# Moving the causal layer's value projection and five weight announcements between two blocks of an expert layer

**Profile.** The page is one execution under the profiler, slowest core; times in us unless marked ns, Lnnn a source line. Parts: engine busy times, 40 slices in busy tenths (PEclk is TensorE's granted clock), DMA queues, the critical chain, the costliest instruction groups (busy, mean ns, idle before and its releaser), DMA issues. The chain is left out here.

```text
span 1835.6 us, 27630 instructions
## 1 busy us (share of the span) xinstructions
PE 1633.0 (89%) x8770; PEld 1115.5 (61%) x8770; DVE 1230.1 (67%) x2197; ACT 742.1 (40%) x1964; POOL 920.1 (50%) x799
## 2 busy tenths in 40 slices
PE   5999977999999999999999996799999389978880
PEld 3677744555555555555555563599998367655780
DVE  5598768777778777777777734566665766655433
ACT  3100102444444444444444442466665166632220
POOL 0377747777788877777778550133332000000636
PEclk9999987999999999999999997599999599978895
DMA  6434344122221222122221004544443610000343
GB/s 197 132 69 94 72 118 117 42 78 78 78 78 41 74 78 70 57 72 78 78 78 38 10 11 160 206 144 129 139 140 89 181 26 0 0 26 15 119 112 107
DMA packets 91472, 157.41 MB, mean 86 GB/s; under 512 B 45841, under 2 KB 70645, under 8 KB 88077
## 3 DMA queue, kind: packets, MB, share of 16 engines
q1 hardware_dynamic: 84301, 138.86, 25.6%
q0 software_dynamic: 7040, 16.92, 3.4%
HBM read 125.31 MB, written 28.48 MB: 84 GB/s over the span
## 5 line engine op out<-in xcount | busy, mean ns | idle before, releaser
L897 ACT ACTIVATE R<-banks 128x400 f32<-128x400 f32 x768 | 326.6, 510 | 318.2 <-PE banks L931 317.4
L713 DVE TENSOR_REDUCE PM<-banks 128x2 f32<-128x964 f32 x320 | 360.9, 1133 | 137.5 <-PE banks L690 137.5
L751 POOL TENSOR_TENSOR EA<-EA,R 128x400 f32<-128x400 f32 x288 | 306.6, 1064 | 119.0 <-ACT R L897 105.6
L931 PE MATMUL banks<-QS,KH 128*128 128x400 f32 x768 | 288.9, 376 | 2.5 <-DMA QB<-ML 2.5
L931 PE MATMUL banks<-QB,KB 128*128 128x400 f32 x768 | 265.6, 346 | 0.0
L731 DVE TENSOR_TENSOR banks<-banks,R 128x400 f32<-128x400 f32 x320 | 183.8, 574 | 27.9 <-ACT R L897 26.7
L540 POOL TENSOR_TENSOR arena<-arena 96x400 f32<-96x400 f32 x128 | 141.3, 1123 | 116.6 <-DVE arena L515 116.4
L941 PE MATMUL banks<-R,KV 128*64 128x400 f32 x960 | 187.5, 512 | 0.0
L931 PEld LDWEIGHTS banks<-QS,KH 128*128 128x128 f32 x768 | 145.2, 189 | 54.5 <-issue 38.4
L690 PE MATMUL banks<-KH,QS 64*128 64x482 f32 x320 | 160.5, 502 | 17.2 <-DVE PM L713 7.7
L690 PEld LDWEIGHTS banks<-KH,QS 64*128 64x128 f32 x320 | 60.7, 190 | 160.6 <-DVE PM L713 86.6
(11 more groups left out here) (287 smaller groups left out, 3251.2 us busy)
## 6 DMA issues: line engine op xcount, KB each, us to landing
arena<-in_ctx_T SPq DMA_DIRECT2D x16, 1444.0 KB
m_stage_d<-in_m_down SPq DMA_DIRECT2D x32, 672.0 KB
QS<-queries SPq DMA_DIRECT2D x16, 800.0 KB, 6.6
m_up<-in_m_up SPq DMA_DIRECT2D x8, 1392.0 KB, 13.0
queries<-q_out_h SPq DMA_DIRECT2D x64, 100.0 KB, 2.4
queries<-q_out_l SPq DMA_DIRECT2D x64, 100.0 KB, 2.4
QB<-queries SPq DMA_DIRECT2D x16, 400.0 KB, 8.2
arena<-recips SPq DMA_DIRECT2D x32, 200.0 KB
```

What stands on the lines that cost most here:

```text
L713: nc.vector.tensor_reduce(PM[:, 2 * i:2 * i + n], banks[:, k:k + n, 0:KW], AX.X, ALU.max).then_inc(red_done, 1)
L751: nc.gpsimd.tensor_tensor(out, first, tile_of(n, 1), ALU.add).then_inc(odd_sum, 1)
L897: nc.scalar.activation(tile_of(n, o), psum[ring_bank(score_tile(b, n, o))][:, 0:CH], ACT.Exp).then_inc(exp_done, 1)
L931: last = nc.tensor.matmul(out, lhs[r][:, keys], heads[:, o], start=lhs is KH, stop=lhs is KB)
```

**Timings so far.**

| | before |
|---|---|
| time, median of 3 runs | 1830.09 us (1828.99 to 1832.86) |
| profiled execution, its own time | 1837.43 us |
| span of that execution in the trace | 1835.6 us |
| TensorE busy | 1633.0 us, 89% |
| ScalarE busy | 742.1 us, 40% |
| VectorE busy | 1230.1 us, 67% |
| mean granted TensorE clock | 0.931 of full speed |
| router's block, last work to first work of the next block | 1124.1 to 1173.1 us |
| experts' block | 1173.1 to about 1445.2 us |

**Task.**

```python
x = x + _L0_xattn_ref(_layernorm(x), ctx_512, ...)
x = x + _L0_ffn_ref(_layernorm(x), router_w, Wg, Wu, Wd)     # 8 experts, 2 for each token
x = x + _L1_xattn_ref(_layernorm(x), ctx_512, Wq, Wkv_expand, Wout)
x = x + _L1_ffn_ref(_layernorm(x), ...)

def _L0_ffn_ref(x, router_w, Wg, Wu, Wd):
    top_vals, top_idx = jax.lax.top_k(xf @ router_w.T, 2)
    top_w = jax.nn.softmax(top_vals, axis=-1)
    for e in range(8):
        h = _silu(xf @ Wg[e].T) * (xf @ Wu[e].T)
        out = out + combine[:, e:e + 1] * (h @ Wd[e].T)

def _L1_xattn_ref(q, latent_kv, Wq, Wkv_expand, Wout):
    kv = latent_kv @ Wkv_expand.T          # needs no output of the layers before
    k, v = jnp.split(kv, 2, axis=-1)
    ...                                    # causal softmax attention, 16 heads
```

**Patch.** The value projection goes from the router's block to the end of the experts' block, behind the last tile's down projection; the copies out of PSUM go with it. The buffers of the latents live through both blocks. The sync engine announces the five early experts at the end of its program of the router's block, and only experts 5 to 7 in the experts' block.

```diff
--- before.py
+++ after.py
@@ -1461,14 +1461,14 @@
 def gated_moe(core, dram, X, ident, normed, results, causal):
 
     nc = core.nc
-    KEYS_FIRST, VALUES_FIRST = 5, 9
+    KEYS_FIRST = 5
     with ExitStack() as ctx:
         weights = GatedWeights(core, ctx, dram)
         rows = GatedRows(core, ctx)
+        latents = CausalLatents(core, ctx, dram)
         with ExitStack() as stage:
             d = Dispatch(core, ctx, stage, dram, "m0_", X, ident, E0, TOK0, False, normed,
                          (weights.rows, None, weights.places))
-            latents = CausalLatents(core, stage, dram)
             with nc.Block() as block:
 
                 @block.sync
@@ -1482,6 +1482,8 @@
                         weights.load_up(sp, e)
                     sp.wait_ge(d.experts_known, 1)
                     weights.load_down(sp, d.tile_expert, 0)
+                    for e in range(weights.EARLY):
+                        weights.announce(sp, e)
                     sp.wait_ge(d.rows_stored, 16)
 
                 @block.gpsimd
@@ -1497,9 +1499,7 @@
                     causal.project_keys(pe, latents, range(KEYS_FIRST))
                     d.tensor_ranks(pe)
                     causal.project_keys(pe, latents, range(KEYS_FIRST, NC * KD))
-                    causal.project_values(pe, latents, range(VALUES_FIRST))
                     d.tensor_lists(pe)
-                    causal.project_values(pe, latents, range(VALUES_FIRST, B))
 
                 @block.scalar
                 def _(act):
@@ -1507,16 +1507,15 @@
                     causal.move_keys(act, range(KEYS_FIRST))
                     d.scalar_shares(act)
                     causal.move_keys(act, range(KEYS_FIRST, NC * KD))
-                    causal.move_values(act)
 
                 @block.vector
                 def _(v):
                     d.vector(v)
 
-        gated_experts(core, X, ident, d, weights, rows, results, causal)
-
-
-def gated_experts(core, X, ident, d, weights, rows, results, causal):
+        gated_experts(core, X, ident, d, weights, rows, results, causal, latents)
+
+
+def gated_experts(core, X, ident, d, weights, rows, results, causal, latents):
 
 
 
@@ -1577,7 +1576,7 @@
                     weights.load_down(sp, d.tile_expert, k)
                 for e in range(weights.EARLY, E0):
                     weights.load_up(sp, e)
-                for e in range(E0):
+                for e in range(weights.EARLY, E0):
                     weights.announce(sp, e)
                 for k in range(BUFS, tiles):
                     sp.wait_ge(down_done, (k - BUFS + 1) * PARTS)
@@ -1662,6 +1661,9 @@
                 turn_hidden(k, 1)
                 down(k, 0)
                 down(k, 1)
+                pe.wait_ge(ht_ready, tiles * PARTS)
+                pe.wait_ge(y_done, tiles)
+                causal.project_values(pe, latents, range(B))
 
             @block.scalar
             def _(act):
@@ -1714,6 +1716,7 @@
                             weights_high(k + 1, i, e)
                     hidden_out(k, 0)
                 hidden_out(tiles - 1, 1)
+                causal.move_values(act)
 
             @block.vector
             def _(v):
```

**Estimate beforehand.** The handover from router's to experts' block bounds the kernel: value copies hold the first open, then the first split awaits an announcement. First product 10.5 us earlier, less 0.5 for competing loads: 1830.1 - 10 = 1820.0 us, between 1815.5 and 1825.0.

**Outcome.** The edit hardly moved the run time (-0.45%).

| | before | after |
|---|---|---|
| time, median of 11 runs each | 1832.52 us (1828.58 to 1838.08) | 1824.46 us (1821.21 to 1829.74) |
| profiled execution, its own time and span | 1837.43 us, 1835.6 us | 1822.59 us, 1820.8 us |
| mean granted TensorE clock in it | 0.931 | 0.939 |

The ratio of the times is 0.9955 with a 95% interval of 0.9944 to 0.9965: 8.2 us less, between 6.4 and 10.3. The 1830.09 us ahead of the prediction were the median of the first 3 runs of the kernel before; over 11 it is 1832.52.

A forecast was written before the change was run, and what follows sets the result against it.

The forecast's parts named there:

- The values hold the router's block open: End of the router's block: the value batches' last copy, ending at 1172.8 on ScalarE, keeps the block from closing.
- The lists run 2.4 us sooner: Router's block, TensorE: without the values, the token lists' second half runs once its operands are there, about 2.4 us sooner.
- The block closes right behind the gather, near 1166.7: End of the router's block: gather ends near 1166.3, block closes by about 1166.7 instead of 1173.
- the forecast's 10.5: Start of the experts' block: TensorE's first product comes near 1170.8 instead of 1181.28, 10.5 us earlier.
- 0.9 us for ScalarE's register load and 3.0 us to the first product: Start of the experts' block: about 0.9 us register load (an estimate), then 3.0 us of split and row work.
- 0.5 us for loads that compete with the first gather: First gather's rows arrive in time; 0.5 us is taken off the gain for loads now competing with it.
- The values cost nothing at the end of the experts' block: Layer's end: sixteen batches take 13.7 us, until 1432.5; VectorE's sums run until 1444.9, so nothing is given back.
- The other side of the forecast: Sync engine's load wait holds router's block beyond 1173, first gather lands some 5 us later; gain eaten, 1832; slower 0.03.

**Why the prediction was right, and where one of its terms was not.**

The main cause of the 8.2 us (0.9955 of the time before, 0.9944 to 0.9965) is that the handover from the router's block to the experts' block had two waits in a row, and each half of the change takes away one. Measured from the end of VectorE's last operand for the token lists, the first expert product came at 18.45 us before and comes at 9.80 us now. With the values alone moved it came at 14.04 us, 4.4 sooner; with the announcements alone moved at 14.25 us, 4.2 sooner; together that is the 8.65 us of the whole change. The shift stays: from the first product to the last tile's last products TensorE took 234.16 us before and 234.10 after.

Point by point:

- **The values hold the router's block open.** Right. The last value copy on ScalarE set its end, 10.2 us after VectorE's last operand; without it the block opens at 5.7 us.
- **The lists run 2.4 us sooner.** Right within 0.15 us for this pair: the gather starts at 2.51 us and not at 4.76. It is not a fixed size, though. With nine value batches put back ahead of the lists only 1.1 us were lost, since in that execution the clock fell later and the keys ahead of them took 3.26 us and not 4.36.
- **The block closes right behind the gather, near 1166.7.** This is the term that was mis-sized. I took the end of the gather's row, 1.15 us behind its start, for the end of GpSimd's work, and added 0.4 us. GpSimd's drain at the block's end goes on for 3.29 us, and the block opens 5.7 us after the end of VectorE's last operand where the forecast said 3.9: 1.8 us of the forecast's 10.5. The drain could be seen before the change (3.27 us, from 1167.3 to 1170.6), hidden behind ScalarE's copies. With the gather moved out of the block the drain took 34 ns, and the block opened at 2.4 us.
- **0.9 us for ScalarE's register load and 3.0 us to the first product.** Right: 1.03 and 3.05 us. (With the block's end at 1166.7 these two terms give 1170.6; the forecast wrote 1170.8.)
- **0.5 us for loads that compete with the first gather.** Not needed: its rows had landed when the block opened. Where the gather was issued at the same moment as the loads, the collision was far larger: 6.2 us from its start until TensorE had the rows, against 3.04 us with the loads held back.
- **The values cost nothing at the end of the experts' block.** Right, though not for the number given. I expected 13.7 us at the slow clock. TensorE comes there from a stretch at full clock, keeps it, and needs 7.12 us. With every batch multiplied twice (14.03 us) the block's end did not move: it came 273.0 us after VectorE's last operand, against 272.7.
- **The other side of the forecast**, the sync engine waiting in the block for a load, did not happen: it was through 10 us before the block opened. There was also more room than the forecast said: in the DMA view before, traffic is 0 from 1161.5 and not from about 1164.

The sum was a gain of 10 us, and 8.65 us are seen in the trace: 1.8 us too much for the block's end, less the 0.5 us taken off for nothing, are 1.3 of the 1.35 us between them. The 1820.0 us lie 4.5 us below the measured 1824.46; 2.4 of these are the kernel before itself, whose median went from 1830.09 to 1832.52 with more runs. The profiled pair alone, 14.8 us apart, would have given nearly twice the gain. 5 us of it lie ahead of the changed part and behind the layer, where both kernels do the same work, and 1.15 at the layer's end, where the results are read back: from the start of the last tile's last products to the block's end it was 29.9 us before and 28.8 after. In the eight profiled executions this stretch took 28.8 to 30.3 us, and with the change and the first gather moved it took 30.2, so the 1.15 us are no gain of the change that these runs show. TensorE's clock rose 1.6 us sooner after the first product than before, and that gave nothing back: TensorE stood idle for 0.88 us after it.

Open is why the drain lasts 3.3 us. It ends after the gather's data has moved (last seen in the slice from 1165 to 1166), but no run changed the size of the gather to tell a wait for the data from a fixed cost. A wait for the data alone does not fit the drain at the end of the experts' block: after the change it runs from 1407.4 to 1413.9, and the last scatter's data has moved by 1409.8.

**What to carry to other kernels.**

Before you take a long job out of a block, list when every engine gets through its end, drains included, and forecast the block's new end by the second latest and not by the last row of work. Here that was GpSimd's drain, through at 1170.6; 2.4 us sooner is 1168.2, and measured on the same scale it was 1168.5. An announcement in program order behind loads that it does not need waits until they are issued (here 4.1 us of issue, and 4.2 us gained by moving it); put it ahead of them, where what it announces has long landed. Filler for an idle engine is free only behind everything that others wait for: look for a place with more room than it needs, as at this layer's end: 17.8 us of room behind values that took 7.1.

**What the runs showed of the hardware.**

- GpSimd's drain at a block's end took 3.22 to 3.29 us in the executions with one indirect gather just ahead of it and 34 ns without. At the end of the experts' block, behind a scatter, it took 6.42 to 6.50 us.
- One gather of 128 rows of 1 KB was ready for TensorE 3.04 us after its start on otherwise idle DMA engines, and 6.2 us after it with two down loads issued 0.15 us behind it.
- The same instructions of TensorE in the router's block differ between executions by the moment when the clock falls: the ranks' sixteen products took 1.55 us in three of the eight profiled executions and 0.89 us in five, and the six key products behind them 4.36 us in the three and 3.10 to 3.33 us in the five. The Trainium skill, page "TensorE: Matmul & The Clock Gate", section "Part 1: The HAM clock gate (the "warmup" mystery)", calls the number of slow products at a kernel's start run-variable; here the same is seen for the fall in mid-kernel.
- An earlier rise of the granted clock did not shorten the experts' products: it rose 3.8 to 6.1 us after the first product in the eight executions, and from that product to the last tile's last ones TensorE took 234.10 to 234.17 us in all of them. Where it rose at 3.8 us, TensorE then stood idle for 0.88 us.
